# One order of all steps in place of rounds, and the first pair's norms side by side

**Profile.** One profiled execution on the slowest core, in us unless ns is written; L12 is line 12 of the kernel. 1 busy time (PEld: TensorE's weight loads), 2 busy tenths in 40 slices (PEclk: granted clock), 3 DMA queues, 4 the chain that ended last, 5 costly groups with the idle time before them and its releaser, 6 DMA issues.

```text
span 708.9 us, 10460 instructions
## 1 busy us (share of the span) xinstructions
PE 601.6 (85%) x3728; PEld 418.8 (59%) x3728; DVE 501.4 (71%) x1664; ACT 234.2 (33%) x561; POOL 196.6 (28%) x272
## 2 busy tenths in 40 slices
PE   5353878986899999997899999998799999688994
PEld 2232434455476666665656676666556777478773
DVE  0546548788767768879887679789875547976474
ACT  2222642225733541170443522452323313036000
POOL 1322033223351522204523331123533201324011
PEclk9655889997879999999999999999889999979998
DMA  5100001000001000000000000000000000000000
GB/s 210 44 0 1 0 1 45 0 1 1 1 0 45 1 1 1 1 1 23 2 21 1 1 1 1 1 12 11 23 1 1 2 1 1 22 23 1 1 22 22
DMA packets 8150, 9.74 MB, mean 14 GB/s; under 512 B 306, under 2 KB 6308, under 8 KB 8100
## 3 DMA queue, kind: packets, MB, share of 16 engines
q1 hardware_dynamic: 8100, 9.09, 4.0%
HBM read 6.03 MB, written 3.06 MB: 13 GB/s over the span
## 4 chain that ended last, share of the span: by engine, by line
PE 47%; DVE 21%; issue 3%; ACT 3%; POOL 1%; POOLq 0%; ACTq 0%; DVEq 0%
PE PS L646 5%; PE PS L798 4%; PE PS L800 4%; PE PS L799 4%; PE PS L753 3%; PE PS L673 3%; PE PS L668 3%; PE PS L589 2%; DVE kept L1317 2%; PE PS L754 2%; PE PS L755 2%; PE PS L776 2%; DVE acc L1317 2%; PE PS L482 2%; DVE ntm L1015 2%
## 5 line engine op out<-in xcount | busy, mean ns | idle before, releaser
L798 PE MATMUL PS<-w_hi,h_hi 128*125 128x512 f32 x192 | 84.0, 438 | 19.0 <-DVE acc L1317 19.0
L1317 DVE SCALAR_TENSOR_TENSOR kept<-PS,comb,kept 125x128 f32<-125x128 f32 x192 | 65.8, 343 | 18.3 <-PE PS L800 18.3
L799 PE MATMUL PS<-w_lo,h_hi 128*125 128x512 f32 x192 | 77.2, 402 | 0.0
L800 PE MATMUL PS<-w_hi,h_lo 128*125 128x512 f32 x192 | 77.1, 402 | 0.0
L1123 DVE TENSOR_TENSOR sm<-PS,weights 125x500 f32<-125x500 f32 x96 | 60.3, 670 | 13.6 <-PE PS L646 13.0
L753 PE MATMUL PS<-f_hi,w_hi 128*128 128x250 f32 x192 | 62.9, 327 | 7.8 <-DVE h_shared L1289 6.3
L646 PE MATMUL PS<-q_own,k 64*125 64x500 f32 x192 | 58.2, 659 | 5.2 <-DVE sm L1123 3.9
L798 PEld LDWEIGHTS PS<-w_hi,h_hi 128*125 128x125 f32 x192 | 36.3, 189 | 41.2 <-DVE acc L1317 32.7
L1015 DVE TENSOR_SCALAR ntm<-PS,mv,rstd 125x128 f32<-125x128 f32 x144 | 48.0, 402 | 14.7 <-POOL rstd L372 14.4
L370 POOL TENSOR_TENSOR ve<-mv,weights 125x6 f32<-125x6 f32 x24 | 4.8, 198 | 193.1 <-DVE mv L1006 193.1
L408 POOL TENSOR_TENSOR q_own<-q,weights 128x500 f32<-128x500 f32 x48 | 49.7, 1048 | 29.7 <-PE PS L646 29.7
(11 more groups left out here) (153 smaller groups left out, 1278.4 us busy)
## 6 DMA issues: line engine op xcount, KB each, us to landing
x<-x_cm SPq DMA_DIRECT2D x8, 375.0 KB, 3.7
out<-kept SPq DMA_DIRECT2D x8, 312.5 KB
kept<-wsplit SPq DMA_DIRECT2D x4, 384.0 KB, 7.7
weights<-wpack SPq DMA_DIRECT2D x1, 884.0 KB, 6.6
out<-kept SPq DMA_DIRECT2D x8, 61.5 KB
weights<-wpack SPq DMA_DIRECT2D x1, 456.0 KB, 3.7
q_own<-wpack SPq DMA_DIRECT2D x2, 4.5 KB
```

The source lines that it names most:

```text
L798: mm(dst, hi, part("expert_out", 0, col, col + BANK), start=hh == 0, stop=False)
L799: mm(dst, hi, part("expert_out", 1, col, col + BANK), start=False, stop=False)
L800: last = mm(dst, lo, part("expert_out", 0, col, col + BANK), start=False, stop=hh == 1)
L1317: V.scalar_tensor_tensor(dst, src, share, dst, ALU.mult, ALU.add).then_inc(S["acc"], 1)
```

**Timings so far.**

| What | Value |
|---|---|
| median of 3 runs | 712.55 us |
| profiled execution, its own time | 710.65 us |
| its span, first to last instruction | 708.9 us |
| TensorE matmul busy | 601.6 us (85%) |
| VectorE busy | 501.4 us (71%) |
| ScalarE busy | 234.2 us (33%) |
| GpSimd busy | 196.6 us (28%) |
| mean granted TensorE clock | 0.919 of full speed |

**Task.**

```python
# block 1: convolutions, feed-forward, pooling
y = layer_norm(conv_expand(silu(conv3(silu(compress(x))))) + x)
y = layer_norm(ff2(gelu(ff1(y))) + y)
h = max_pool3(y)                                       # 748 tokens
# block 2: linear attention with decay, causal
n = layernorm(h); q, k, v, decay = heads(n)
a = rms_norm(out_proj(decayed_causal_attention(q, k, v, decay))) * scale
h = h + a
# block 3: shared expert and top 2 of 4 experts in the chosen one of 2 groups
f = layer_norm(layernorm(h)) * g + b
h = h + shared(f) + sum_e comb[:, e] * (swiglu(f @ w_in) @ w_expert[e])
```

**Change tried.** The rounds, with the lag of each stage, are given up. Each stage's generators for all pairs are chained, and one string of 544 letters, the same for all four engines, says which stage makes the next step. In the new string A of the next pair may start while B and C of earlier ones still run: counted from 0, A of pair 2 starts at step 121 (before 118), A of pair 3 at 247 (before 254), B of pair 1 at 118 (before 121), and C of pair 0 ends at 259 (before 250). C of the last pair starts at step 488 in both, and has the last 56 steps alone. Apart from that the mix inside the spans is a different one.

For the first pair the three layer norms run their parts side by side, `tm` for both sequences, then `norm` for both, then `cm` for both, on all engines. Later pairs keep the order of before. The arithmetic is the same.

```diff
+def norm_order(p):
+    parts = ("tm", "norm", "cm")
+    if p == 0:
+        return [(part, s) for part in parts for s in range(2)]
+    return [(part, s) for s in range(2) for part in parts]
-LAG = dict(A=0, B=1, C=2)
-ROUNDS = PAIRS + LAG["C"]
-ORDERS = [
-    "A" * 38,
-    ("BABAABAABBABBAABABBABAABABABABBBAABBBBBABBBAABABBABBBBAAABBBABBAAAAAAAAAABBABBBA"),
...
-    "C" * 56,
-]
+_COMMON = ("AAAAAAAAAAAAAAAAAAAAAAAAAAAAAAAAAAAAAAABABBABBABABBABBABABBABBABBABBABABABBABBAABBBABAABABABBABA"
...
+           "CBCBBBCBCCCCCCCCCCCCCCCCCCCCCCCCCCCCCCCCCCCCCCCCCCCCCCCCCCCCCCCC")
+ORDERS = dict(PE=_COMMON, ACT=_COMMON, DVE=_COMMON, POOL=_COMMON)
-def walk(**stages):
-    for t in range(ROUNDS):
-        running = {n: stage(t - LAG[n]) for n, stage in stages.items() if 0 <= t - LAG[n] < PAIRS}
-        for n in ORDERS[t]:
-            name = next(running[n])
+def walk(engine, **stages):
+    steps = {n: itertools.chain.from_iterable(map(stage, range(PAIRS))) for n, stage in stages.items()}
+    for n in ORDERS[engine]:
+        name = next(steps[n])
             assert name in STEPS[n], (n, name)
...
# VectorE, and in the same way the other engines and the norms z and h
-                for s in range(2):
-                    statistics(0, s)
-                    yield f"y_tm{s}"
-                    normalise(0, s)
-                    yield f"y_norm{s}"
-                    yield f"y_cm{s}"
+                for part, s in norm_order(p):
+                    if part == "tm":
+                        statistics(0, s)
+                    if part == "norm":
+                        normalise(0, s)
+                    yield f"y_{part}{s}"
```

More of the change, by code:

```diff
@@ L15 @@
+import itertools
 from contextlib import ExitStack
@@ L108, in b_steps @@
     return steps, tail
-LAG = dict(A=0, B=1, C=2)
-ROUNDS = PAIRS + LAG["C"]
-ORDERS = [
-    "A" * 38,
-    ("BABAABAABBABBAABABBABAABABABABBBAABBBBBABBBAABABBABBBBAAABBBABBAAAAAAAAAABBABBBA"),
[L118 to L122, removed]
-    "C" * 56,
-]
-STEPS = dict(A=sum(a_steps(), []), B=sum(b_steps(), []), C=[f"c{n}" for n in range(BACK)])
-def walk(**stages):
-    for t in range(ROUNDS):
-        running = {n: stage(t - LAG[n]) for n, stage in stages.items() if 0 <= t - LAG[n] < PAIRS}
-        for n in ORDERS[t]:
-            name = next(running[n])
-            assert name in STEPS[n], (n, name)
+STEPS = dict(A=sum(a_steps(), []), B=sum(b_steps(), []), C=[f"c{n}" for n in range(BACK)])
+_COMMON = ("AAAAAAAAAAAAAAAAAAAAAAAAAAAAAAAAAAAAAAABABBABBABABBABBABABBABBABBABBABABABBABBAABBBABAABABABBABA"
+           "ABABABAABAABBABAAAACBABCAABCACCBCACBBCBCACBACBCABCBACBACBBCABBACABCBCBCACBCABACBBCABCBACCACCABCA"
+           "CABBCCBCAACBCACBACACBBCABBCCBACBACABACAACACACAACCBACBBAACBBABCBCACACBACCBBCBCBBCBCBCBCCACBACACBC"
+           "ACBACACBACBACBCACBACBBCACCBABCBBCCABCAACABCCBBAABCCBACABBCCCACBBCCBACBACACBACAACCCCCCBCBACBBCAAC"
+           "BACBCABACCBBBCBBCBBBCBBCBCBCBCBCBCBCCBCBCBCBCBCBCBCBCBCBCCBCCCBCBBCBCCBBCCCCCCCCCCCCCCBCCBCCCCCC"
+           "CBCBBBCBCCCCCCCCCCCCCCCCCCCCCCCCCCCCCCCCCCCCCCCCCCCCCCCCCCCCCCCC")
[4 more added lines that the diff above has]
+        name = next(steps[n])
+        assert name in STEPS[n], (n, name)
 PER_PAIR = dict(
@@ L467, in c_stage @@
                     yield f"c{n}"
-            walk(A=a_stage, B=b_stage, C=c_stage)
+            walk("POOL", A=a_stage, B=b_stage, C=c_stage)
         @block.tensor
@@ L516, in a_stage @@
                     yield f"expand{c}"
-                for s in range(2):
-                    for c in range(NCH):
-                        pe.wait_ge(*(after("y_ready", p, c + 1) if s and not wide else after("r1_ready", p, 4)))
-                        to_tm(r, s, c, a_bank(p, s, c)).then_inc(S["pe_t"], 1)
-                    yield f"y_tm{s}"
-                    yield f"y_norm{s}"
-                    for c in range(NCH):
-                        pe.wait_ge(*after("norm", p, sc(s, c) + 1))
-                        to_cm(ntm, s, c, a_bank(p, s, c)).then_inc(S["pe_back"], 1)
-                    yield f"y_cm{s}"
+                for part, s in norm_order(p):
+                    if part == "tm":
+                        for c in range(NCH):
+                            pe.wait_ge(*(after("y_ready", p, c + 1) if s and not wide else after("r1_ready", p, 4)))
+                            to_tm(r, s, c, a_bank(p, s, c)).then_inc(S["pe_t"], 1)
+                    if part == "cm":
+                        for c in range(NCH):
+                            pe.wait_ge(*after("norm", p, sc(s, c) + 1))
+                            to_cm(ntm, s, c, a_bank(p, s, c)).then_inc(S["pe_back"], 1)
+                    yield f"y_{part}{s}"
                 pe.wait_ge(*after("y_ready", p, 4))
@@ L547, in a_stage @@
                     yield f"ff2{c}"
[L549 to L558, removed]
+                for part, s in norm_order(p):
+                    if part == "tm":
+                        for c in range(NCH):
+                            pe.wait_ge(*(after("z_ready", p, c + 1) if s and not wide else after("r2_ready", p, 4)))
+                            to_tm(r, s, c, a_bank(p, s, c)).then_inc(S["pe_t"], 1)
+                    if part == "cm":
+                        for c in range(NCH):
+                            pe.wait_ge(*after("norm", p, 4 + sc(s, c) + 1))
+                            to_cm(ntm, s, c, a_bank(p, s, c)).then_inc(S["pe_back"], 1)
+                    yield f"z_{part}{s}"
@@ L559, in a_stage @@
                 yield "pool0"
                 yield "pool1"
[L562 to L575, removed]
+                for part, s in norm_order(p):
+                    if part == "tm":
+                        pe.wait_ge(*after("pooled", p, 2 * s + 2))
+                        for c in range(NCH):
+                            if wide:
+                                pe.wait_ge(*after("z_ready", p, sc(s, c) + 1))
+                            else:
+                                pe.wait_ge(*(after("n3_ready", p, c + 1) if s else after("z_ready", p, c + 3)))
+                            to_tm(h, s, c, a_bank(p, s, c)).then_inc(S["pe_t"], 1)
+                    if part == "cm":
+                        for c in range(NCH):
+                            pe.wait_ge(*after("norm", p, 8 + sc(s, c) + 1))
+                            to_cm(ntm, s, c, a_bank(p, s, c)).then_inc(S["pe_back"], 1)
+                    yield f"h_{part}{s}"
@@ L813, in _ @@
             pe.wait_ge(w_first, 16)
-            walk(A=a_stage, B=b_stage, C=c_stage)
+            walk("PE", A=a_stage, B=b_stage, C=c_stage)
         @block.scalar
@@ L835, in a_stage @@
                 yield "expand1"
[L836 to L843, removed]
+                for part, s in norm_order(p):
+                    if part == "cm":
+                        for c in range(NCH):
+                            act.wait_ge(*after("pe_back", p, sc(s, c) + 1))
+                            A(y[s][:, cols(c)], PS[:, a_bank(p, s, c), 0:CH], ACT.Identity,
+                              bias=vec("conv_b"), scale=vec("conv_g")).then_inc(S["y_ready"], 1)
+                    yield f"y_{part}{s}"
                 for c in range(NCH):
@@ L849, in a_stage @@
                 yield "ff21"
[L850 to L857, removed]
+                for part, s in norm_order(p):
+                    if part == "cm":
+                        for c in range(NCH):
+                            act.wait_ge(*after("pe_back", p, 4 + sc(s, c) + 1))
+                            A(z[s][:, cols(c)], PS[:, a_bank(p, s, c), 0:CH], ACT.Identity,
+                              bias=vec("ff_b"), scale=vec("ff_g")).then_inc(S["z_ready"], 1)
+                    yield f"z_{part}{s}"
@@ L858, in a_stage @@
                 yield "pool0"
                 yield "pool1"
[L860 to L874, removed]
+                for part, s in norm_order(p):
+                    if part == "tm":
+                        if p >= 3:
+                            act.wait_ge(stored, (p - 2) * STORES)
+                        if p == 1:
+                            act.wait_ge(w_low, len(staged))
+                        for c in range(NCH):
+                            act.wait_ge(*after("stats", p, 8 + sc(s, c) + 1))
+                            A(kept[p % 3][s][0:TOK, c * TPC:(c + 1) * TPC, :], tm_bank(a_bank(p, s, c)),
+                              ACT.Identity).then_inc(S["h_copied"], 1)
+                    if part == "cm":
+                        for c in range(NCH):
+                            act.wait_ge(*after("pe_back", p, 8 + sc(s, c) + 1))
+                            A(n3[s][:, cols(c)], PS[:, a_bank(p, s, c), 0:CH],
+                              ACT.Identity).then_inc(S["n3_ready"], 1)
+                    yield f"h_{part}{s}"
@@ L970, in _ @@
             act.wait_ge(cleared, 8)
-            walk(A=a_stage, B=b_stage, C=c_stage)
+            walk("ACT", A=a_stage, B=b_stage, C=c_stage)
         @block.vector
@@ L1040, in a_stage @@
```

(14 more changed lines are left out.)

**After the run.** The edit saved 7.5% of the run time.

The changed kernel takes 658.50 us (median of 4 runs, 654.98 to 661.52) against 712.07 us for the kernel before on the same chip: a ratio of 0.9246, with a 95% interval of 0.9196 to 0.9295. That is 53.6 us less, where 15 were forecast. The profiled execution took 654.98 us, with a span of 653.2.

A forecast was written before the change was run, and what follows sets the result against it. The prediction took a serial chain to bound the first 76 us and TensorE the rest. From 712.5 us it took 12.5 for the norms and 2.5 for the order, giving 697.5 us, between 690 and 704.

The forecast's parts named there:

- The norms of the first pair: First pair's three norms: both sequences side by side cover power waits and turnarounds, about 12.5 us less.
- stays exposed at each norm's ends: First pair's norms: an unsized part of the waits and turnarounds remains uncovered, deducted in reaching about 12.5 us.
- Nothing else runs yet, so all of it reaches the end: First pair's norms: with no other work running, the whole saving of about 12.5 us shortens the kernel.
- TensorE-bound, this part should change little: From 76 us to the end: TensorE, busy 565 of 633 us, is the limit; 2.5 us less.
- a few: Round ends: a few gaps like TensorE's 6.9 us wait for VectorE's accumulation, 600 to 640 us, can be won.
- The single order moves stage boundaries by only a few steps: Stage boundaries after the norms: they barely move, and the last pair's 56 C steps still stand alone.
- The strongest way to the other side: Two middle spans: VectorE-heavy steps meet, TensorE waits some 8 us more in each; about 716 us; slower 0.07.

**Why the forecast failed.**

The forecast was 697.5 us, with 690 to 704 as its range; it named the direction rightly and was 39 us too high. Main cause: the new interleaving of the three stages' steps, which brought 38.5 us by itself (674.7 us against 713.2 with the new order and the norms as before), and which the forecast had put at 2.5.

**The norms of the first pair: right in mechanism, mis-sized by 3 us.** The forecast said that VectorE's statistics of one sequence would fill the wait for GpSimd's power of the other, and that the turnaround between the sequences would go, and took 12.5 us for the three norms. With the norms' order changed alone the kernel took 696.1 us, 17.1 us less than before (interval about 13 to 21). In the traces each norm went from 15.2 to 15.7 us down to 9.9 to 10.4, 5.3 us each and 15.9 for the three. The term was 3 us short for two reasons. The turnarounds were priced at 3 to 4 us where three of 1.6 are 4.8, and a part was taken off that "stays exposed at each norm's ends", which the traces don't have: the six waits for GpSimd's power (10.4 us) and the three turnarounds make 15.2 us, and in the trace after none of them is left.

**"Nothing else runs yet, so all of it reaches the end": right.** With the norms' order changed alone the later stretches kept their length within the 4 us by which executions differ (107.0 against 106.9 us, 151.3 against 150.4, 155.5 against 151.5 from gate to gate), and TensorE's clock behind the first pair's norms stayed at a mean of 0.95. The gains of norms alone and order alone, 17.1 and 38.5, add up to 55.6 against 53.6 measured for both.

**"TensorE-bound, this part should change little": this step failed.** For the 633 us behind the first pair's norms the forecast took 565 us of busy TensorE as a floor and put the new order at 2.5 us; it brought 38.5. In that stretch TensorE was idle for 68 us and ran part of the time at 1.2 GHz (mean 0.95), so the room was far more than 2.5 us. From pair 0's q projection (the first matmul behind those norms) on, the changed kernel needs 597.1 us instead of 634.9. TensorE's idle time falls from 67.7 to 51.2 us there, and its busy time from 567.1 to 545.9 with the same 3613 matmuls. A part of the second is clock: in this stretch the time at the lower level fell from 65 to 41 us by the clock records of the traces (the other 16 us of the whole span's 40 lie ahead of it), and a matmul that starts every 0.22 us at the upper level starts every 0.43 at the lower. By an estimate from these rows, 24 us less at half the rate are worth 12 us at the most, so the rest of the 21 us would be waiting that the rows count as busy. No run isolated the two. The Trainium skill, "TensorE: Matmul & The Clock Gate", section "What's actually happening", says that the clock has these two levels and follows how busy the engine has been of late; by that rule, fewer gaps give a faster clock too, and the traces agree.

**A mean hid the imbalance.** Averaged over a round TensorE was 93% busy and VectorE 81%. But near the end of the first round with all three stages, between 322 and 342 us, VectorE was full (19.7 of 20 us) while TensorE idled for 4.9, after 20 us in which VectorE had 4.5 to spare. The kernel before, in the columns PE, PEld, DVE, ACT and POOL:

```profile
302.00:322.00 20.00, 18.66 (x95) 13.25 (x93) 15.49 (x46) 15.10 (x47) 3.45 (x4) 1.00 0.00 1
322.00:342.00 20.00, 15.15 (x75) 11.62 (x76) 19.71 (x84) 3.02 (x7) 7.02 (x14) 1.00 0.08 20
```

So the trace of before showed this, and the forecast did not price it beyond "a few" of such gaps. Its example was TensorE's wait for VectorE's accumulators, 6.9 us in one stretch of 40; that stretch hardly changed (5.6 us), but the same wait over the whole trace was 19.0 us and fell to 8.5. With the new mix inside the old rounds, and the norms side by side, the kernel took 669.5 us, 26.6 us below the 696.1 with the norms alone; about 10 of those come from the 80 steps in which attention of pair 0 meets the convolutions of pair 1 (686.0 us with the new mix only there).

**"The single order moves stage boundaries by only a few steps": true, and worth 11 us.** Those few steps fill a hole: with the new mix and the rounds kept, four expert steps ran alone where the second pair's attention ends, with VectorE busy for 10.5 of 20 us and the granted clock at 0.83. Opening only that boundary, with the new mix, gave 659.1 us after 669.5 with all of them closed, 10.4 of the 11.0.

**The strongest way to the other side, a redrawn mix that costs more than the norms bring: it exists, but not here.** Keeping the old mix and only shifting its stages to the new starts and ends, by 2.1 places a step on average, gave 746.4 us, 50 us slower than the norms alone, with TensorE's waits for accumulators at 30.8 us instead of 8.5. The danger that the forecast priced at 16 us is three times that size. The new string, which moves a step by 4.6 places on average, is the fast one. So the order of steps is worth about 90 us between a poor and a good string, and neither sign nor size follows from how far the steps move.

**What to carry to other kernels.**

Where several stages share in-order engines, look at the busy time of both leading engines in windows much shorter than a round: a stretch in which the second engine is full and the first idles, next to one in which it is the reverse, is the room that a new order can win, and time at the lower clock is a part of it. A change of such an order can't be judged by how far it moves steps or where its stages begin. Give it a wide range on either side: here two orders lay 38 us below and 50 us above the old one, in a stretch with 68 us of idle TensorE, and the gap that the forecast had looked at was 6.9 us. How far these sizes hold for other kernels was not measured. Side-by-side handling of two independent chains on an otherwise idle core is the part that can be summed from rows, and here each wait and each turnaround that the other chain covers counted in full (15.2 us by the rows, 15.9 in the traces).

**What was not expected of the hardware.**

The first pair's twelve convolution matmuls, the same in all kernels and with nothing else running, took 4.05, 5.52, 6.01, 6.02, 6.60 and 7.05 us in different profiled executions (4.05 in three of the eight). In the timelines, the changed kernel and the one with the norms alone:

```profile
10.36 4.05 PE L485 MATMUL PS<-conv,weights 128*128 128x375 f32 x12 [1.24 <-ACT conv L807]
```
```profile
10.37 6.60 PE L485 MATMUL PS<-conv,weights 128*128 128x375 f32 x12 [1.24 <-ACT conv L807]
```

All begin within a microsecond of each other. Inside the rows there are two rates: in the kernel before, the first matmuls start 0.63 us apart and the last 0.31, and in the changed one all but the first are 0.32 apart. The granted clock doesn't show it, as the windows from 10 to 18 us have 1.00 in every run; that the clock is the cause is read from the two rates, which are as 1 to 2. So up to 3 us of a run's time differ from execution to execution, and 2.0 of the 17.9 us by which pair 0's q projection came earlier after the change are this and not the norms. The Trainium skill, "TensorE: Matmul & The Clock Gate", section "What's actually happening", says that the length of the slow phase at the start varies between runs of the same kernel; by that rule the spread is to be expected, and the two rates in these rows agree with it.
